# Unread dense products on TensorE before each block of weighted sums in the late part of two attention stages

**Trace summary.** How to read it: one execution, slowest core, us unless ns; L and a number is a source line. 1 busy time by engine, 2 the same in 40 slices (tenths; PEclk the granted TensorE clock), 3 DMA queues, 4 the chain that set the end, 5 groups by cost and what they waited for, 6 DMA issues and landing times. The chain is left out here.

```text
span 1044.4 us, 18136 instructions
## 1 busy us (share of the span) xinstructions
PE 926.0 (89%) x6702; PEld 465.0 (45%) x6702; DVE 703.4 (67%) x1537; ACT 585.1 (56%) x1118; POOL 229.1 (22%) x515
## 2 busy tenths in 40 slices
PE   5237999999999999889999788995899999999898
PEld 3212333333327776556777444553333333333554
DVE  7978999998415655666474384446989999841542
ACT  2334777878746665223767423343368788884332
POOL 4551333222110012410010140113022222221100
PEclk9655999999979999999999899997599999998999
DMA  4151112100011000000000100005211110000000
GB/s 106 53 159 32 33 33 94 32 3 3 2 35 77 1 1 1 2 1 1 1 2 1 47 11 20 1 1 173 69 34 32 33 33 2 3 2 1 1 21 20
DMA packets 23871, 30.68 MB, mean 29 GB/s; under 512 B 5840, under 2 KB 16464, under 8 KB 23504
## 3 DMA queue, kind: packets, MB, share of 16 engines
q1 hardware_dynamic: 23784, 29.54, 9.6%
HBM read 21.79 MB, written 7.34 MB: 28 GB/s over the span
## 5 line engine op out<-in xcount | busy, mean ns | idle before, releaser
L1389 DVE TENSOR_REDUCE negmax<-side_ps 128x2 f32<-128x1024 f32 (+3 forms) x256 | 286.0, 1169 | 26.9 <-PE side_ps L1277 26.1
L1462 ACT ACTIVATE probs<-score_ps 128x512 f32<-128x512 f32 (+2 forms) x360 | 177.3, 566 | 49.5 <-PE score_ps L1312 47.9
L1462 ACT ACTIVATE probs_lent<-score_ps 128x512 f32<-128x512 f32 (+2 forms) x280 | 140.4, 573 | 61.5 <-PE score_ps L1312 60.7
L1312 PE MATMUL score_ps<-q_stack,k_stack 54*128 54x512 bf16 (+3 forms) x768 | 168.1, 350 | 5.7 <-ACT probs_lent L1462 2.0
L1277 PE MATMUL side_ps<-k_stack,q_stack 54*128 54x512 bf16 (+3 forms) x768 | 136.3, 364 | 7.3 <-DVE negmax L1389 6.5
L1973 DVE SCALAR_TENSOR_TENSOR x<-banks,share,x 128x128 f32<-128x128 f32 x256 | 71.9, 345 | 75.0 <-PE banks L1924 74.1
L1924 PEld LDWEIGHTS banks<-w_moe,square 128*128 128x128 f32 x768 | 100.4, 191 | 46.5 <-issue 41.3
L1924 PE MATMUL banks<-w_moe,square 128*128 128x128 f32 x768 | 101.6, 275 | 0.8 <-DVE x L1973 0.4
L1909 PE MATMUL banks<-xT_first,w_moe 128*128 128x512 f32 x192 | 99.7, 605 | 0.0
L1312 PEld LDWEIGHTS score_ps<-q_stack,k_stack 54*128 54x128 bf16 x768 | 54.2, 96 | 94.3 <-ACT probs L1462 38.7
L1335 PE MATMUL sums_ps<-probs,v_tok 128*9 128x512 f32 (+3 forms) x848 | 91.7, 513 | 1.0 <-ACT sums L1452 0.8
(11 more groups left out here) (279 smaller groups left out, 1371.4 us busy)
## 6 DMA issues: line engine op xcount, KB each, us to landing
parts_rot<-probs_lent SPq DMA_DIRECT2D x4, 768.0 KB, 3.7
q_stack<-rows SPq DMA_DIRECT2D x192, 2.0 KB
parts_ali<-probs_lent SPq DMA_DIRECT2D x4, 768.0 KB, 3.9
w_pair<-w_pair SPq DMA_DIRECT2D x1, 2561.0 KB, 8.7
w_moe<-w_moe SPq DMA_DIRECT2D x1, 1540.0 KB, 6.7
q_stack<-parts_rot SPq DMA_DIRECT2D x16, 96.0 KB
k_stack<-parts_rot SPq DMA_DIRECT2D x16, 96.0 KB
q_stack<-parts_ali SPq DMA_DIRECT2D x16, 96.0 KB
```

The source lines that it names most:

```text
L1312: last = pe.matmul(score_slot(m)[:, at:at + b - a], k_stack[own(s), first + kt * P:first + (kt + 1) * P], q_stack[own(s), first + a:first ...
L1389: last = dve.tensor_reduce(negmax[:, :, pair, first:first + step * (len(segments) - 1) + 1:step], bank[:, :, 0:len(segments) * n_keys * P] ...
L1462: act.activation(probs_of(g, i)[:, j, 0:w], score_slot(m)[:, 0:w], ACT.Exp).then_inc(exp_done.sem, 1)
```

**Starting point.**

| What | Value |
|---|---|
| time, median of 3 (range) | 1044.64 us (1044.25 to 1051.92) |
| profiled execution | 1046.96 us, its span 1044.4 us |
| busy share of PE, DVE, ACT, POOL | 89%, 67%, 56%, 22% |
| mean granted TensorE clock | 0.922 |
| last early item of the first attention, last turn of its sums | 280.17 us, 307.90 us |
| the same in the second attention | 929.38 us, 956.83 us |
| weigh items after the last early item | 16 and 18, and three turns in each |
| half clock (0.50) in between, from the windows | about 287.9 to 301.5 us; about 939.9 to 946.3 us |

**Computes.**

```python
att = jnp.einsum('bhqd,bhkd->bhqk', q, k) * (1.0 / math.sqrt(D))
bias = jnp.where(causal, slopes * rel, -jnp.inf)
att = jax.nn.softmax(att + bias[None], axis=-1)
y = jnp.einsum('bhqk,bhkd->bhqd', att, v)
```

**Change tried.** A bfloat16 matmul of the identity (128x128) with the first 512 columns of the masks goes into a bank of `side_ps` that nobody reads any more: once before each weigh and twice before each turn, in both long attentions, for all items behind the last early one. It stands ahead of the item's waits. With the counts above that is 34 and 12, together 46 products.

```diff
+def fill(core, pe, bank, times):
+
+    for _ in range(times):
+        pe.matmul(bank, field(core.masks, MASKS, "ident"), core.masks[:, 0:CW], start=True, stop=True)
...
+FILL_WEIGH, FILL_TURN = 1, 2
...
+    LAST_EARLY = max(n for n, item in enumerate(PE_ORDER) if item[0] == "early")
...
             for n, item in enumerate(PE_ORDER):
                 if n == TAIL_TURN:
                     tail.turn(pe, score_ps)
+                if n > LAST_EARLY and item[0] in ("weigh", "turn"):
+                    fill(core, pe, side_ps[:, 1, 0, :], FILL_WEIGH if item[0] == "weigh" else FILL_TURN)
                 if item[0] == "score":
```

**Effect.** Run time went up by 0.81%.

| What | Before | After |
|---|---|---|
| time, median of 20 (range) | 1051.24 us (1039.14 to 1054.6) | 1056.12 us (1048.09 to 1062.34) |
| ratio after / before | | 1.0081, 95% interval 1.0057 to 1.0106 |
| profiled execution, its span | 1046.96, 1044.4 us | 1058.14, 1056.4 us |
| mean granted clock of the profiled execution | 0.922 | 0.925 |

By the ratio's interval the kernel is slower by 6 to 11 us; the two medians lie 4.9 us apart and the means 7.2 us (1048.79 and 1056.00). The 1044.64 us of before was the median of three executions; over 20 it is 1051.24 us, so the result is judged by the ratio.

What follows compares the result with a forecast made beforehand. In the late part TensorE was taken to set the pace at both ends, ScalarE and GpSimd in the middle. 1044.6 + 9 - 6.5 gave 1047 us with the clock held in both attentions; predicted 1047.5 us, 8 in 10 between 1041 and 1054.5.

Steps and rivals of the forecast that it cites:

- the products' price: Gross cost of the 46 added products in both attentions: 7 us where TensorE is full plus 2 us in the middles, 9 us.
- the clock's return: Late parts: if fills hold the clock through 13.6 and 6.4 us of half clock, at most 6.5 us is won.
- the base: Time of the kernel before, from which the forecast started: 1044.6 us.
- The third itself: Share of the 20 us at half clock taken as the most to win, as ScalarE is busy there too: 6.5 us.
- the case that the prediction priced at 1047 us: Clock held in the late parts of both attentions; one half chance given for each attention.
- the price of one product: A fill between weighs where TensorE is full, in a period of 1.30 us: 0.2 to 0.3 us.
- The counts: Some six weighs before the copy of the sums and eight after it where TensorE is full: 28 x 0.25 = 7 us.
- the middle: Late part where ScalarE and GpSimd set the pace: five or six weighs' fills add about 1 us per attention, 2 in all.
- the range: Forecast time between 1041 and 1054.5 us, given 8 in 10.

**Why the prediction was wrong.**

The measured cause: the 34 products before weighs (the weighted sums) cost TensorE 11 us of time in which it had other work, and the half clock that they took away was worth only 4 us. The kernel became 0.8% slower (ratio 1.0081, 1.0057 to 1.0106), with a median of 1056.12 against 1051.24 us. Forecast was 1047.5 us, 2.9 above the 1044.64 then known, within 1041 to 1054.5. Three terms of the sum 1044.6 + 9 - 6.5 were mis-sized: the products' price was 11 and not 9 us, the clock's return 4.3 and not 6.5 us, and the base 1051.24 and not 1044.6 us.

Three measures are used below. The late part of an attention runs from the last early item (work of the next stage, put in between) to the last turn (the matmuls that bring the sums back to token rows). An execution's half-clock time follows from its span and mean clock. The own part is what is left of a difference in span when 0.32 us is taken off for each microsecond of half clock, the slope over 106 executions of seven kernels.

**What was right.** That the change removes nothing and only adds work to a full TensorE; that products before a turn are nearly free in the wait for the copy of the sums (with these alone the own part of the time changed by -0.1 us, with a standard error of 0.5); that the stretch at half clock could be held up, and that by less than its length counts. The reason to give the clock only a third of its time was that ScalarE is busy too; the executions of all kernels show 0.32 us of span for 1 us of half clock, and the late part of the first attention, at 23.28 us with full clock, took 25.32 and 27.73 us with 6.8 and 13.7 us of half clock. The third itself was a guess and not worked out from the rows, so that its size came out is luck. Over 20 executions the half-clock time fell from 169.0 to 155.6 us, by 13.4 with a standard error of 2.7. It doesn't fall in every execution: with twice as many products a trace still has 3.4 us at half in the late part of the second attention.

**The first step that failed: the return of the clock.** "Half clock lasts 13.6 and 6.4 us", and a third of these 20 us to win when it is held in both attentions. (The 6.4 was misread: the clock's share of 0.68 in the window of 946 to 947 us puts the end at 946.6, so it is 6.8 us.) This took one trace for the rule. In that trace's own terms the 6.5 us are right: its late parts took 27.73 and 27.45 us, and with products before turns only, at full clock, 23.44 and 25.42, which is 6.3 us less. But a second trace of the same kernel has 6.8 and 3.4 us of half clock there. With products behind the last score alone, and none before it, the late part of the first attention had no half clock at all. The trace of the whole change had full clock in both late parts, the case that the prediction priced at 1047 us, and over its executions the half-clock time fell by 13.4 us, not 20: the return was 13.4 x 0.32 = 4.3 us instead of 6.5. The Trainium skill, page "TensorE: Matmul & The Clock Gate", section "Part 1: The HAM clock gate", states that the activity monitor runs freely and doesn't start anew with a kernel, so that the clock's turning points differ from run to run. The two traces of before agree in that these points differ (68 against 85 us of half clock between the attentions, 621.48 against 629.54 us for the same work); they don't show the reason.

**The second: the price of one product.** The prediction took 0.2 to 0.3 us each and 9 us in all. By its words a period of 1.30 us from weigh to weigh holds a weigh of 1.04 us, start to end, which leaves 0.26 us for the two scores between. But the scores start 0.98 us behind the weigh's start, before its end, so the trace of before had 0.32 us there:

```profile
931.48 1.04 PE L1335 MATMUL sums_ps<-probs,v_tok 128*9 128x512 f32 x8
932.46 0.39 PE L1312 MATMUL score_ps<-q_stack,k_stack 54*128 54x512 bf16 x2
932.78 1.05 PE L1335 MATMUL sums_ps<-probs,v_tok 128*9 128x512 f32 x8
```

Measured were 0.32 us from the product's start to its weigh's, and 0.44 us where weighs stand back to back (0.86 us from weigh to weigh without, 1.30 with one), because the weighs then no longer follow each other closely. By trace, the late parts with all products against those with the turns' products alone, all at full clock, are 11.2 us longer; by the executions the own part is 10.9 us. The part that goes with the columns is some 0.2 us: a second product in a row adds 0.22 us, and one of 64 columns stands 0.13 us before its weigh. The Trainium skill, same page, section "Wait — 56ns, not 53.3ns?", states 215.7 ns from start to start for 512 columns at full clock, and the trace's 0.22 us agrees. The rest of the 0.32 us, some 0.10, is put down to the change from row tiles or column strips to the full array and back; that is argued and not shown, as no run has a product in the same tile form as its neighbours. The Trainium skill, page "TensorEngine Tiling (Array Packing)", section "Key Properties", states that a change of tiling mode drains the engine; the 0.10 us that stay at 64 columns and the 0.12 us between weighs fit that, and no run tells it from other causes.

**The counts, and the middle.** 14 products in each attention were taken to stand where TensorE is full, 28 for 7 us. The order has 4 and 6 ahead of the middle and 6 and 6 behind it, 22 in all. Between the traces with all products and with those before turns only, both at full clock, these cost 8.3 us: 3.25 ahead (0.33 each) and 5.06 behind the last score (0.42 each). The wrong count hid part of the low price. The five or six of each middle, 12 in all, were priced at 2 us, for the waits on ScalarE and GpSimd. They cost 2.85 us between the same two traces (0.24 each), and with products in the middle only the own part was +2.7 us, against +4.2 us for as many behind the last score. Some of it hides, less than was thought.

**The base and the range.** Most of the miss in the number comes from the base. The sum started from 1044.64 us, the median of three executions, which lay 6.6 us under the median of 20; the forecast is 8.6 us under the measured 1056.12. The measured ratio on the old base would be 1053.1 us, inside the range. The 20 executions of before reach from 1039.14 to 1054.6 us. In the 41 of the same kernel that have a clock on record (1040.07 to 1054.74 us) the spans follow the half-clock time with some 1 us of scatter left, so the clock is behind that spread, and the range had no term for it.

**What to carry to other kernels.**

A product that only keeps the clock up has a price on TensorE, 0.32 us with 512 columns here and 0.44 us between blocks that otherwise follow each other closely; put it only where TensorE waits anyway. Twelve before the turns, in the wait for the copy of the sums, cost nothing that could be measured and left a ratio of 0.9967 (0.9936 to 0.9997), 34 more before the weighs turned that into 1.0081. How much of the 0.9967 the twelve earn by the clock is open: their half-clock time is 8.6 us less than before with a standard error of 4.3. Before pricing a half-clock stretch, look at it in more than one execution: its worth is its mean length times what the other engines let through, here 0.32 us for each microsecond.

**What the runs showed of the hardware.**

- Half-clock time differs between executions of the same kernel: 163 and 181 us in the two traces of before. The work between the attentions is the same in all eight traces (two of before and one of each variant); three needed 621 to 624 us for it, with 65 to 75 us of half clock, five 626 to 630 us, with 82 to 85 us. The number of products doesn't order them: one of the five is a kernel without any.
- A full-array product between two groups of matmuls in four column strips costs more than its own time: 0.32 us from its start to the next group's, and 0.12 us more because the group ahead of it takes 0.98 us from start to next start instead of 0.86.
- The same busy share went with both clocks. In the second attention, behind the first turn, TensorE was busy 1.23 of 2 us in three traces. In the first trace of before the clock fell to half at the end of that stretch (939.8 us), with twice as many products it fell behind it, and with products before the turns only it stayed full:

```profile
938.00:940.00 2.00, 1.23 (x7) 0.35 (x5) 1.97 (x4) 2.00 (x5) 0.93 (x2) 0.95 0.00 0
...
952.00:954.00 2.00, 1.23 (x7) 0.39 (x5) 1.97 (x4) 2.00 (x6) 1.00 (x2) 1.00 0.00 0
954.00:956.00 2.00, 2.00 (x9) 0.41 (x12) 0.06 (x1) 1.87 (x5) 1.73 (x3) 0.54 0.00 0
...
935.00:937.00 2.00, 1.23 (x7) 0.39 (x5) 1.97 (x4) 2.00 (x6) 0.98 (x2) 1.00 0.00 0
937.00:939.00 2.00, 2.00 (x14) 0.46 (x13) 0.09 (x1) 1.89 (x5) 1.76 (x3) 1.00 0.00 0
```
